# Orders around attention units 0 and 7, held-back fills, and scale work on ScalarE in an audio-tower layer

**Trace summary.** One profiled execution on the slowest core, in us unless ns is written; L12 is line 12 of the kernel. 1 busy time (PEld: TensorE's weight loads), 2 busy tenths in 40 slices (PEclk: granted clock), 3 DMA queues, 4 the chain that ended last, 5 costly groups with the idle time before them and its releaser, 6 DMA issues.

```text
span 72.7 us, 1493 instructions; the slowest of 8 cores (72.0 to 72.7 us)
## 1 busy us (share of the span) xinstructions
PE 64.0 (88%) x547; PEld 48.5 (67%) x547; DVE 53.7 (74%) x152; ACT 34.4 (47%) x78; POOL 24.2 (33%) x38
## 2 busy tenths in 40 slices
PE   5999979799999999999999899999779978588910
PEld 2493639499978889889778555977679745156700
DVE  3000766696993889986996937999999999999950
ACT  0801443632675309959331534987869963200000
POOL 7800333992598000330032024422242043920000
PEclk9999999999999999999999999999999999999996
DMA  0497999995000000000000000000000000000014
GB/s 0 136 242 158 325 256 339 364 359 190 2 0 0 0 0 0 9 0 5 0 0 9 0 0 0 5 0 0 0 9 0 0 0 0 0 0 0 0 38 118
DMA packets 3155, 4.66 MB, mean 64 GB/s; under 512 B 247, under 2 KB 2125, under 8 KB 3149
## 3 DMA queue, kind: packets, MB, share of 16 engines
q1 hardware_dynamic: 3040, 4.49, 21.2%
q10 hardware_dynamic: 109, 0.09, 0.5%
HBM read 4.29 MB, written 0.28 MB: 63 GB/s over the span
## 4 chain that ended last, share of the span: by engine, by line
PE 49%; DVE 33%; issue 5%; ACT 4%; POOL 3%; DVEq 1%; POOLq 0%; ACTq 0%
PE pair L283 12%; PE pair L225 7%; PE pair L298 5%; DVE sl L784 4%; PE pair L232 4%; PE pair L255 3%; PE pair L311 3%; DVE amx L810 3%; PE pair L281 3%; PE pair L397 3%; PE pair L263 2%; DVE hq L839 2%; DVE sl L810 2%; DVE u L832 2%; PE pair L323 2%
## 5 line engine op out<-in xcount | busy, mean ns | idle before, releaser
L225 PE MATMUL pair<-const-bfloat16-1.0 128*128 128x512 bf16 x49 | 16.6, 421 | 0.8 <-PEq L1036 0.8
L283 PE MATMUL pair<-k,qblk 128*128 128x69 f32 x80 | 12.5, 288 | 0.0
L283 PEld LDWEIGHTS pair<-k,qblk 128*128 128x128 f32 x80 | 11.6, 192 | 0.1
L353 PE MATMUL pair<-xdT,w 128*128 128x138 f32 x64 | 10.7, 289 | 1.0 <-ACT xdT L535 0.8
L353 PEld LDWEIGHTS pair<-xdT,w 128*128 128x128 f32 x64 | 9.4, 190 | 2.6 <-ACT xdT L535 1.4
L281 PE MATMUL pair<-causal,rows 69*128 69x69 bf16 x40 | 7.9, 198 | 0.7 <-DVE yb L691 0.7
L522 ACT ACTIVATE pT<-pair 69x552 f32<-69x552 f32 x8 | 5.0, 627 | 7.0 <-PE pair L298 7.0
L974 POOL TENSOR_TENSOR h<-att,yb 69x256 f32<-69x256 f32 x4 | 3.0, 747 | 15.2 <-DVE att L720 15.2
L966 POOL TENSOR_TENSOR qblk<-q,small 128x552 f32<-128x552 f32 x6 | 7.2, 1215 | 2.3 <-ACT q L509 2.2
L225 PEld LDWEIGHTS pair<-const-bfloat16-1.0 128*128 128x128 bf16 x49 | 4.9, 105 | 3.9 <-issue 2.1
L548 ACT ACTIVATE sl<-pair,small,taps_w 128x138 f32<-128x138 f32 x16 | 6.8, 457 | 0.3 <-PE pair L353 0.2
(11 more groups left out here) (91 smaller groups left out, 118.9 us busy)
## 6 DMA issues: line engine op xcount, KB each, us to landing
xin<-in_x SPq DMA_DIRECT2D x4, 256.0 KB, 5.3
w<-in_w1T SPq DMA_DIRECT2D x1, 1024.0 KB, 9.8
w<-in_w2T SPq DMA_DIRECT2D x1, 1024.0 KB, 11.8
wqk<-in_wqkT SPq DMA_DIRECT2D x2, 256.0 KB, 6.4
wv<-in_wvT SPq DMA_DIRECT2D x1, 256.0 KB, 7.9
big<-in_late SPq DMA_DIRECT2D x1, 162.5 KB, 7.2
out<-res SPq DMA_DIRECT2D x1, 128.0 KB
fb<-in_bands SPq DMA_DIRECT2D x1, 99.0 KB
```

What stands on the lines that cost most here:

```text
L225: pe.matmul(bank[at], nc.const_aps.tensor(1.0, (P, P), BF16), nc.const_aps.tensor(1.0, (P, 512), BF16), start=True, stop=True, skip_group_ ...
L283: mm = pe.matmul(bk[:, c * T:(c + 1) * T], qblk[:, m, j, c * P:(c + 1) * P], k[:, m, tok(j)], start=False, stop=c == QC - 1, skip_group_ch ...
L353: mm = pe.matmul(bank[FFN_BANKS[n % len(FFN_BANKS)]][:, 0:width(g)], w1[:, c, m * P:(m + 1) * P], xdT[:, c, toks(g)], start=c == 0, stop=c ...
```

**Starting point.**

- time, median of 3 runs: 74.66 us (74.66 to 74.73)
- profiled execution, its own time: 74.77 us
- span of its slowest core: 72.7 us (all cores 72.0 to 72.7)
- TensorE busy: 64.0 us (88%), fillers included (16.6 us)
- VectorE busy: 53.7 us (74%)
- ScalarE busy: 34.4 us (47%)
- GpSimd busy: 24.2 us (33%)
- chain that ended last: TensorE 49%, VectorE 33%, issue 5%, ScalarE 4%, GpSimd 3%

**Reference program.**

```python
h = _L0_tok_ref(x, L0_tok_h0)              # two levels of an 8-tap low-pass filter with stride 2: 256 tokens -> 69
h = h + _L0_attn_ref(_layernorm(h), W, b)  # causal attention, 16 heads of 16
h = h + _L0_ffn_ref(_layernorm(h), w1, conv_w, conv_b, w2)

def _L0_ffn_ref(x, w1, conv_w, conv_b, w2):
    h = bit_linear(x, w1)                  # 256 -> 1024; x rounded to 8 bits per row, w1 to -1, 0, 1 times its mean
    h = depthwise_conv1d(h.transpose(0, 2, 1), conv_w, conv_b)   # 3 taps along the tokens
    h = silu(h.transpose(0, 2, 1))
    return bit_linear(h, w2)               # 1024 -> 256, rounded in the same way
```

**Patch.** Around unit 0, VectorE adds the bias of item 2 ahead of item 3's shift, and ScalarE keeps the second pair of projections ahead of item 3's first norm; TensorE gets one filler behind unit 0's scores; GpSimd's fills wait until VectorE's two fills are done. Around unit 7, VectorE takes unit 7's maximum and subtraction ahead of item 1's second norm; item 2's residual moves from GpSimd to VectorE; TensorE turns item 1's quantised rows and makes the first hidden tile ahead of turning item 3's attention output, with two fillers where there were five, and without the one that stood ahead of the hidden tiles. In the hidden layer, the factors `a2w` of both groups and the diagonal of group 0 move from VectorE to ScalarE; group 1's diagonal stays. The lines that declare two new semaphores are left out.

```diff
...
@@ -365,7 +365,10 @@
 
             def spread_scale(g):
 
-                pe.wait_ge(f_scale, 4 * (g + 1))
+                if g:
+                    pe.wait_ge(f_scale, 7)
+                else:
+                    pe.wait_ge(dg_done, 2)
                 pe.matmul(bank[4][:, 0:width(g)], ones[0:T, 0:P], dg[:, batches(g)[0]:batches(g)[-1] + 1].rearrange("p b t -> p (b t)"),
                           start=True, stop=True).then_inc(s2_pe, 1)
 
@@ -416,6 +419,7 @@
             pe.wait_ge(c_cast, 2)
             pe.wait_ge(c_causal, 1)
             scores(0)
+            keep_clock(1, 6)
             turn_xn(2)
             turn_xn(3)
             scores(1)
@@ -455,13 +459,14 @@
             turn_scores(7)
             turn_o(2)
             values(6)
-            keep_clock(2, 3)
+            keep_clock(1, 3)
+            turn_xd(1)
             values(7)
-            keep_clock(3, 3)
+            pe.wait_ge(xdT_done, 1)
+            keep_clock(1, 2)
+            hidden(0, 0)
             turn_o(3)
-            turn_xd(1)
-            keep_clock(1, 0)
-            for m in range(4):
+            for m in range(1, 4):
                 hidden(0, m)
                 keep_clock(1, 0)
             keep_clock(3, 0)
@@ -534,6 +539,19 @@
                 act.wait_ge(xdT_pe, j + 1)
                 act.copy(xdT[:, :, tok(j)], bank[2 + j % 2][:, 0:CK * T].rearrange("p (c t) -> p c t", t=T)).then_inc(xdT_done, 1)
 
+            def diagonals():
+
+                act.wait_ge(f_scale, 3)
+                for j in batches(0):
+                    act.activation(dg[:, j], idf[0:T, 0:T], ACT.Copy, scale=a2r[:, j:j + 1]).then_inc(dg_done, 1)
+
+            def rescale(g):
+
+                of_g = slice(*GROUPS[g])
+                act.wait_ge(f_scale, 3 * g + 2)
+                act.wait_ge(w_mean, 2)
+                act.activation(a2w[:, of_g], a2c[:, of_g], ACT.Copy, scale=wmean[0:T, 1:2]).then_inc(a2w_done, 1)
+
             def keep_scale():
 
                 act.wait_ge(s2_pe, 1)
@@ -592,9 +610,9 @@
             keep_qk(0, 0)
             keep_qk(0, 1)
             first_norm(2)
-            first_norm(3)
             keep_qk(0, 2)
             keep_qk(0, 3)
+            first_norm(3)
             keep_xT(2)
             keep_xT(3)
             for n in range(4):
@@ -620,8 +638,8 @@
             exponentials(6)
             keep_o(2)
             exponentials(7)
+            keep_xd(1)
             keep_o(3)
-            keep_xd(1)
             act.activation(unused[:], ones[0:1, 0:1], ACT.Silu)
             for m in range(4):
                 middle_tap(0, m)
@@ -652,9 +670,12 @@
             silu(1, 1)
             middle_tap(1, 6)
             middle_tap(1, 7)
+            diagonals()
+            rescale(0)
             keep_scale()
             silu(1, 2)
             silu(1, 3)
+            rescale(1)
             act.wait_ge(res_done, 3)
             save(act, 2, 3, slice(0, MAIN))
             act.wait_ge(res_done, 4)
@@ -662,9 +683,9 @@
 
         @block.vector
         def _(dve):
-            def stats(src, st, mv, ve, count, counted, kept, var_ready, j):
-
-                dve.wait_ge(kept, j + 1)
+            def stats(src, st, mv, ve, count, counted, kept, n, var_ready, j):
+
+                dve.wait_ge(kept, n)
                 dve.bn_stats(st[:, j], src).then_inc(count, 1)
                 dve.wait_ge(count, j + 1)
                 dve.bn_aggr(mv[:, j], st[:, j]).then_inc(counted, 1)
@@ -678,7 +699,7 @@
 
             def first_stats(j):
 
-                stats(bank[j][0:T, 0:C], y_st, y_mv, y_ve, y_stat, y_mean, y_pe, y_var, j)
+                stats(bank[j][0:T, 0:C], y_st, y_mv, y_ve, y_stat, y_mean, y_pe, j + 1, y_var, j)
 
             def first_shift(j):
 
@@ -722,7 +743,13 @@
 
             def second_stats(j):
 
-                stats(h1[:, j], h_st, h_mv, h_ve, h_stat, h_mean, h1_done, h_var, j)
+                kept, n = (h1_dve, 1) if j == 2 else (h1_done, min(j + 1, 3))
+                stats(h1[:, j], h_st, h_mv, h_ve, h_stat, h_mean, kept, n, h_var, j)
+
+            def residual(j):
+
+                dve.wait_ge(o_att, j + 1)
+                dve.tensor_tensor(h1[:, j], att[:, j], yb[:, j], ALU.add).then_inc(h1_dve, 1)
 
             def second_norm(j):
 
@@ -815,14 +842,14 @@
                 of_g, nb = slice(*GROUPS[g]), len(batches(g))
                 dve.wait_ge(amxT_pe, g + 1)
                 dve.tensor_reduce(a2[:, of_g], bank[4][0:T, 0:nb * P].rearrange("p (b n) -> p b n", n=P), AX_X, ALU.max).then_inc(f_scale, 1)
-                dve.wait_ge(f_scale, 4 * g + 1)
+                dve.wait_ge(f_scale, 3 * g + 1)
                 dve.tensor_scalar(a2c[:, of_g], a2[:, of_g], EPS, 1.0 / 127.0, ALU.max, ALU.mult).then_inc(f_scale, 1)
-                dve.wait_ge(f_scale, 4 * g + 2)
+                dve.wait_ge(f_scale, 3 * g + 2)
                 dve.reciprocal(a2r[:, of_g], a2c[:, of_g]).then_inc(f_scale, 1)
-                dve.wait_ge(f_scale, 4 * g + 3)
-                dve.tensor_tensor(dg[:, of_g], idf[0:T, 0:T].unsqueeze(1).broadcast_to((T, nb, T)),
-                                  a2r[:, of_g].unsqueeze(2).broadcast_to((T, nb, T)), ALU.mult).then_inc(f_scale, 1)
-                dve.tensor_scalar(a2w[:, of_g], a2c[:, of_g], wmean[0:T, 1:2], None, ALU.mult).then_inc(a2w_done, 1)
+                if g:
+                    dve.wait_ge(f_scale, 6)
+                    dve.tensor_tensor(dg[:, of_g], idf[0:T, 0:T].unsqueeze(1).broadcast_to((T, nb, T)),
+                                      a2r[:, of_g].unsqueeze(2).broadcast_to((T, nb, T)), ALU.mult).then_inc(f_scale, 1)
 
             def scale_hidden(n):
 
@@ -858,10 +885,10 @@
             dve.wait_ge(c_late, 16)
             dve.tensor_copy(causal[:], big[0:T, CAUSAL:CAUSAL + T]).then_inc(c_causal, 1)
             fill(0)
+            add_bias(2, 2)
             first_shift(3)
-            add_bias(2, 2)
+            fill(1)
             add_bias(3, 3)
-            fill(1)
             add_bias(0, 3)
             add_bias(1, 3)
             largest(0)
@@ -892,11 +919,12 @@
             attended(1)
             quantise(0)
             second_stats(1)
-            second_norm(1)
             largest(7)
             shift(7)
+            second_norm(1)
             quantise(1)
             attended(2)
+            residual(2)
             second_stats(2)
             attended(3)
             second_norm(2)
@@ -982,10 +1010,12 @@
             for j in range(B):
                 root(y_rs, y_ve, y_var, y_rstd, j)
             pool.wait_ge(c_early, 16)
+            pool.wait_ge(q_dve, BY_DVE)
             for unit in range(BY_DVE, UNITS):
                 fill(unit)
             for j in range(B):
-                residual(j)
+                if j != 2:
+                    residual(j)
                 root(h_rs, h_ve, h_var, h_rstd, j)
             for i in range(FK // 2):
                 add_tap(0, i)
```

More of the change, by code:

```diff
@@ L161, in build @@
         oT_pe, oT_kept, o_pe, o_rinv, o_att = sem("oT_pe"), sem("oT_kept"), sem("o_pe"), sem("o_rinv"), sem("o_att")
-        h1_done, h_stat, h_mean, h_var, h_rstd = sem("h1_done"), sem("h_stat"), sem("h_mean"), sem("h_var"), sem("h_rstd")
+        h1_done, h1_dve, h_stat, h_mean, h_var, h_rstd = sem("h1_done"), sem("h1_dve"), sem("h_stat"), sem("h_mean"), sem("h_var"), sem("h_rstd")
         x2_done, x2_max, a_clip, a_scale = sem("x2_done"), sem("x2_max"), sem("a_clip"), sem("a_scale")
@@ L168, in build @@
         f1_pe, cv_mid, cv_copy, cv_add, cv_left, cv_right = sem("f1_pe"), sem("cv_mid"), sem("cv_copy"), sem("cv_add"), sem("cv_left"), sem("cv_right")
-        sl_done, amx_done, amxT_pe, f_scale = sem("sl_done"), sem("amx_done"), sem("amxT_pe"), sem("f_scale")
+        sl_done, amx_done, amxT_pe, f_scale, dg_done = sem("sl_done"), sem("amx_done"), sem("amxT_pe"), sem("f_scale"), sem("dg_done")
         s2_pe, s2_kept, u_pool, a2w_done, u_done, hq_done = sem("s2_pe"), sem("s2_kept"), sem("u_pool"), sem("a2w_done"), sem("u_done"), sem("hq_done")
```

**Predicted.** The path was taken to run through VectorE around unit 0 and in the hidden layer, with a TensorE wait around unit 7. Gains 0.2 + 0.34 + 0.1 + 0.44 = 1.08 us gave 73.6 us, between 73.1 and 74.2.

**Effect.** The edit saved 0.66% of the run time.

The changed kernel took 74.29 us (median of 4 runs, 74.22 to 74.35), the kernel before 74.69 us in the same comparison (74.66 to 74.95). The ratio is 0.9934 with a 95% interval of 0.9905 to 0.9963: faster by 0.3 to 0.7 us, where 1.08 us was forecast, and the time lies outside the range of 73.1 to 74.2 us.

A forecast was written before the change was run, and what follows sets the result against it.

The forecast's parts named there:

- Unit 0: Around unit 0: bias add ahead of shift starts unit 0 about 0.45 us earlier, filler takes back 0.25; about 0.2 carries on.
- Unit 7: Around unit 7: TensorE's 0.34 us wait for shifted scores goes; fewer fillers, less work moved ahead, net about 0.1 us.
- The residual of item 2 on VectorE: Around unit 7: fills VectorE's 0.83 us gap waiting for GpSimd; VectorE then waits for TensorE, so the gain stays off the path.
- Scale work on ScalarE: Hidden layer: first group's diagonal and rescaling, 0.44 us, leave VectorE's path; diagonal perhaps 0.25 us later, within GpSimd's slack.
- The way to a slower kernel: Ahead of fifth hidden tile: TensorE idles about 1 us, clock falls to 1.2 GHz, costing about 2 us: 75.5 us; slower 0.06.
- GpSimd's held-back fills: Around unit 0: the fills are wanted microseconds later and should cost nothing.

**Why the prediction was wrong about the size.**

**Main cause.** The time fell by 0.40 us between the medians and not by 1.08, in the main because the third part of the change, the diagonal and factors on ScalarE, brought two roundings on VectorE to a time when GpSimd was still scaling, and the two engines block each other there. (GpSimd multiplies the first group's hidden rows by their scale in four tiles, and VectorE rounds each tile.) VectorE reached the last maximum 0.49 us sooner by it, and lost 0.63 us in the two roundings right behind, which took 1.43 us instead of 0.80. With GpSimd's third and fourth tile held until the two roundings were done, and nothing else altered, they took 0.29 us each, and the path became 0.34 us shorter: 0.82 us won at the roundings, 0.48 us lost to a clip and a diagonal that then ran beside the held tiles. The third part alone on the old kernel left the path 0.14 us longer, and without it the changed kernel's path was 0.14 us shorter. So a part that was to bring 0.44 us cost 0.14 us, and this miss of 0.58 us is most of the 0.68 us between forecast and medians.

**Unit 0: right in size, and the cause of the wait was left out.** It was said that the scores come about 0.45 us earlier, because a bias add need no longer stand behind a shift that waits for GpSimd's fourth root, less a filler of about 0.25. Measured: 0.45 less 0.21. With this part alone the 0.24 us carried through. What was not asked is why that root came late: in the kernel before it took 1.19 us on the slowest core, beside VectorE's fill for unit 0 (12.71 to 13.43 us), where the other three roots took 0.55 us. With the third part alone, which keeps the old order here, two of the eight cores had this root at 0.55 us although it overlapped the fill, and there unit 0's scores came 2.00 us after the first kept query, as early as with the new order. So the wait that this part took off the path looks like the same block the other way round, with GpSimd as the engine kept out.

**Unit 7: right.** It was said that a wait of 0.34 us of TensorE for unit 7's shifted scores goes, with 0.1 us net from the fillers. From the value projection to item 3's attention output the trace shows 0.48 us less: 0.41 us up to the turn of unit 7's scores and 0.07 us behind it. The residual of item 2 on VectorE stayed off the path as said: a wait of 0.41 us for TensorE took the place of the wait for GpSimd.

**Scale work on ScalarE: the step that failed.** It was said that 0.44 us leaves VectorE's path; up to the last maximum of the second group 0.49 us did. It was also said that ScalarE makes the diagonal perhaps 0.25 us later "which GpSimd's scaling has slack for". The delay was right: from group 0's scale to the start of GpSimd's scaling it was 2.49 us instead of 2.20. As slack of data it was there: the two roundings read GpSimd's first and second tile, done by about 62.2 us, and begin at 62.35 us. What the prediction put at nothing is that GpSimd must also be finished. VectorE 0.49 us earlier and GpSimd 0.29 us later took 0.78 us off GpSimd's lead over the last maximum, 1.89 to 1.11 us. GpSimd needs about 3.0 us for its four tiles, so now two of its instructions fall beside the roundings where only one did, and the roundings took 1.43 us instead of 0.80.

The trace of the kernel before had this price on show. Its timeline, VectorE and GpSimd, at the same roundings:

```profile
63.25 0.77 POOL L959 TENSOR_TENSOR u<-sl,s 128x276 f32<-128x276 f32 x1
63.51 0.67 DVE L839 TENSOR_SCALAR hq<-u 128x276 bf16<-128x276 f32 x1
...
64.10 0.29 DVE L839 TENSOR_SCALAR hq<-u 128x276 bf16<-128x276 f32 x1
```

The same instruction takes 0.67 us beside GpSimd's fourth tile (until 64.02) and 0.29 us right after it. Had the two lengths been compared, a second blocked rounding could have been reckoned with: by an estimate 0.67 - 0.29 = 0.4 us or somewhat more, and a forecast of 74.0 to 74.2 us.

The Trainium skill's page "SBUF — State Buffer" (section "Who interferes with whom") states that whichever of VectorE and GpSimd comes second on their shared ports is blocked fully, for the whole instruction of the first. The traces agree: the roundings that began after a GpSimd tile had begun took 0.67 us before the change and 0.72 and 0.87 us after it, and 0.29 us with no tile beside them.

**The way to a slower kernel: did not come.** It was said that TensorE might stand idle for about 1 us ahead of the fifth hidden tile and its granted clock fall to 1.2 GHz. It did stand idle for 1.05 us there, but its granted clock stayed at 1.00 (2.4 GHz) in the gap and behind it, on all eight cores.

**Left open.** What GpSimd's held-back fills are worth by themselves was not tried; their mean went from 1215 to 1113 ns, off the path. The parts sum to -0.58 us inside a core; the medians show -0.40 and the ratio -0.49, within an interval of 0.3 to 0.7. What makes up the difference of 0.1 to 0.2 us is not shown; that the cores begin 0.7 to 0.9 us apart in the two traces is one candidate. That GpSimd's fourth root is kept out by VectorE's fill was not tested by a run of its own.

**What to carry to other kernels.**

Moving work off the bottleneck engine changes who runs beside whom: before counting the gain, shift the engine's next instructions by it in the timeline and look at what GpSimd does at that time. Compare the shortest and the longest length of an instruction of one shape in the trace: here a spread of 0.29 to 0.67 us marked a block that showed in no wait of the blocked engine. A slack of data is not enough where two engines block each other; the other engine must be finished, or be held until the short instructions are through. Holding it moves the block to what runs next: of 0.82 us won here, 0.48 us was lost again behind it.

**What the runs showed of the hardware.**

The block is coarse: a rounding on VectorE that needs 0.29 us took 0.67 to 0.87 us and ended 0.15 to 0.16 us after the GpSimd instruction beside it. It also reaches tiny instructions: a clip of 69x2 numbers took 0.31 us beside GpSimd, ending 0.02 us after it, and 0.16 us without; a diagonal of 69x138 took 0.63 us and 0.30. The kernel before shows the clip both ways too, 0.28 us beside one of GpSimd's additions and 0.17 us without. The maximum of 128x414 ahead of the roundings is not touched: it takes 0.62 to 0.63 us in every kernel here, always with GpSimd's scaling beside it. In the other direction hundredths of a microsecond decide: in the six traces GpSimd's fourth root took 0.54 to 0.55 us on every core where it began 0.12 us or more ahead of VectorE's fill, and where it began 0.06 to 0.07 us ahead it took 1.19 or 1.20 us on most cores and 0.55 or 0.56 us on three. And a wait put on GpSimd, whose work is off the path, shortened the path by 0.34 us.
